# Eight-core feed-forward, linear attention, feed-forward block: contiguous input layouts, eight products fewer, and a new instruction order

## The chip, the cores and the metric

The kernel runs on all 8 cores of one Trainium2 chip. Each core works on one of eight sequences (1024 tokens of 256 features) and shares nothing with the others. The time of a run is the device time of the slowest core, in microseconds. A core has a matrix engine (PE), a vector engine (DVE), a scalar engine (ACT), a general engine (POOL) and a queue engine (SP) that issues DMA transfers. PE writes to eight banks of PSUM, and the other operands lie in SBUF.

## The reference

```python
x = x + 0.5 * ffn(layernorm(x), w_gate, w_up, w_down)
x = x + attention(layernorm(x), qkv_w, qkv_b, out_w, out_b)
x = x + 0.5 * ffn(layernorm(x), w_gate, w_up, w_down)
# ffn: down(silu(gate(x)) * up(x)), hidden size 768, int32 weights times 1/127
# attention, 16 heads of 16 features, causal and without softmax:
qkv = x @ qkv_w + qkv_b                      # q, k, v
q1, k1 = elu(q) + 1, elu(k) + 1
context = einsum(q1, cumsum(outer(k1, v)))   # over the positions so far
norm = einsum(q1, cumsum(k1))
out = (context / (norm + 1e-6)) @ out_w + out_b
```

## The kernel before, in words

A core treats its tokens as two halves (h = 0, 1) of 512 tokens, each of four tiles (t) of 128 tokens. The program is written out by hand for each engine, as a list of calls in the function `program` of that engine; the engines meet only at semaphores, so the list is the order in which an engine does its work. A copy of the list stands behind a branch on `use_split` (lines 270 to 280), for weights out of range, and isn't executed here.

There are six layer norms (two halves, three of them): `ln_stats` (DVE, L726 to L741) makes mean and variance, `pow_rstd` (POOL, L356) the reciprocal root, `ln_apply` (DVE, L751) the normed `xn`, `transpose_xn` (PE, L1167) turns it in PSUM, `copy_xt` (ACT, L470) writes its upper float16 part `xT`, and `lo_of_xt` (DVE, L760) the lower one.

A feed-forward has 12 steps n (two halves of six tiles of the hidden size), 24 in all. `gate_up(n, 0)` and `gate_up(n, 1)` are four products each (L1143); the scalar engine makes `silu` (L477), the vector engine `gate_times_up` (L771), which writes `h`; ACT rounds it to float16 (`hi_of_h`, L485), POOL makes the rest (`lo_of_h`, L381), and `down(n)` (L1223, eight products) adds to the output. The gate of step n+1 waits for the silu of step n, and the up of step n+1 for the h of step n, since one PSUM bank serves each. After the last `down` of a half, `residual` (DVE, L787) adds to `xr`.

Attention of a half: `project_qk` (four groups of six products) and `project_v` (two of twelve) on PE; `elu_parts` (ACT, L497 to L506), `min_of` (DVE, L798) and `q_or_k` (DVE, L808) for q and k; `v_bank` (DVE, L815) for v; `second_heads` (POOL, L368); `score` and `mask` (PE L1298, DVE L841); `transpose_k`, `key_values`, `states` (PE, PE, and DVE L857, a scan) for the sums of outer products over chunks of 64 tokens; `past` (PE, L1335), which multiplies q by the state before its chunk; `values` (PE, L1353). The norm goes through `scan` (DVE, L828), `head_sums` (POOL, L374), `denominators` (PE, L1371), `reciprocals` and `spread`. `add_b_out` (POOL, L362) adds the output bias to `xr` ahead of the attention output.

The first chunk of a sequence has no past, and before multiplies q with a tile of zeros, `no_state` (L1331 to L1334):

```python
if m:
    before = state[rows, h, f, :, m - 1]
else:
    before = state[rows, 0, f, :, 2 * T - 1] if h else no_state[rows, :]
```

At the start PE does 17 products of zeros (`keep_clock`, L1149), POOL clears two halves of `v_tok` (L348, L349), and DVE makes an identity. SP issues fourteen input transfers, in this order: the first half of x, gate and up weights in two parts, down weights, second half of x, three biases, attention weights. `float16_of` (ACT, L457) and `float16_of_up`, `float16_of_down` (DVE, L941, L946) turn integer weights to float16. `masks` (DVE, L916 to L929) makes the constants of attention.

Of the kernel before, what the change touches and what calls it, by code (L numbers as in the profile page):

```python
# [71 lines left out]
def build(nc, x, w_gate, w_up, w_down, w_qkv, b_cols, b_v, w_out, b_out, out):  # L72
    x_t = x.rearrange("(h t p) e -> h p t e", h=2, p=P)
    out_t = out.rearrange("(h t p) e -> h p t e", h=2, p=P)

    with ExitStack() as ctx:
# [14 lines left out]
        bqk = sb("bqk", [P, 4])  # L91
        minus_bqk = sb("minus_bqk", [P, 4])
        bqk_up = sb("bqk_up", [P, 4])
        bv = sb("bv", [P, E])
        bo = sb("bo", [P, E])
# [66 lines left out]
        no_state = sb("no_state", [P, GROUP])  # L162
# [131 lines left out]
        def _(sp):  # L294
            def load_gate_up(i):
                cols = PARTS[i]
                for j, (dst, src) in enumerate(((wg, w_gate), (wu, w_up))):
                    sp.dma_start(dst[:, :, cols].bitcast(I32),
                                 src[:, cols].rearrange("(k p) n -> p k n", p=P)).then_inc(gate_up_loaded[j][i], 16)

            def load_x(h):
                for i in range(2):
                    sp.dma_start(xin[:, h, 2 * i:2 * i + 2], x_t[h, :, 2 * i:2 * i + 2]).then_inc(x_loaded[h][i], 16)
# [4 lines left out]
            sp.dma_start(wd[:, :, :].bitcast(I32),  # L308
                         w_down.rearrange("(k p) n -> p k n", p=P)).then_inc(w_down_loaded, 16)
            load_x(1)  # L310
            sp.dma_start(bqk[:, :], b_cols).then_inc(biases_loaded, 16)
            sp.dma_start(bv[:, :], b_v.broadcast_to([P, E])).then_inc(biases_loaded, 16)
            sp.dma_start(bo[:, :], b_out.broadcast_to([P, E])).then_inc(biases_loaded, 16)
            for i, (dst, src) in enumerate(((wqkv, w_qkv), (wo, w_out))):
                sp.dma_start(dst[:, :, :], src.rearrange("(k p) n -> p k n", p=P)).then_inc(att_w_loaded[i], 16)

            def program(split, b):
                for h in range(2):
                    for i in range(2):

                        sp.wait_ge(res_done, b * N_DN + (4 + 2 * h + i + 1 + 2))
                        sp.dma_start(out_t[h, :, 2 * i:2 * i + 2], xr[:, h, 2 * i:2 * i + 2]).then_inc(x_stored[h], 16)
# [17 lines left out]
        def _(pool):  # L340
# [51 lines left out]
            def program(split, b):  # L392
# [5 lines left out]
                lo_of_h(split, b, 2)  # L398
                pow_rstd(ln + 2)
                lo_of_h(split, b, 3)  # L400
# [5 lines left out]
                lo_of_h(split, b, 8)  # L406
                add_b_out(b, 0)
                lo_of_h(split, b, 9)
# [7 lines left out]
                add_b_out(b, 1)  # L416
                second_heads(b, 1, 0)
                second_heads(b, 1, 1)
                head_sums(b, 1, 0)
# [1201 lines left out]
```

## Time and profile before

| | |
|---|---|
| median of 3 runs, us | 149.2 (148.41 to 149.5) |
| the profiled execution, us | 148.04 |
| its span on the slowest core (core 0), us | 146.0 |
| spans of the other cores, us | 143.9 to 145.0 |
| PE busy, us (share of the span) | 127.8 (88%) |
| DVE busy | 106.5 (73%) |
| ACT busy | 69.0 (47%) |
| POOL busy | 58.6 (40%) |
| bytes moved by DMA | 6.11 MB, nearly all before 26 us |

The span runs from a core's first instruction to its last, so 2.04 us of the profiled execution lie around it. PE has the most work, and the others hold it up only where it stands idle.

### The profile page before, as it was taken

To read this page: it belongs to the slowest core of one execution; us is meant where nothing else is said; L and a number is where in the kernel's file an instruction comes from. 1 tells how busy PE (TensorE), PEld (TensorE's weight loads), DVE (VectorE), ACT (ScalarE), POOL (GpSimd) and SP (SyncE) were. 2 spreads that over 40 slices of the span, in tenths; PEclk is the share of its full clock that TensorE was granted. 3 is DMA by queue.
4 is the path that set the end of the run, shared out by engine and by line. 5 is a ranking of instruction groups with operands and counts; after the bars stand their busy time and mean duration, and the time that the engine had idled before them with its cause. 6 is when DMAs were issued, how large, how long until landed. Compare 5 with 4: busy or idle time off the path is not lost.

```text
span 146.0 us, 4564 instructions; the slowest of 8 cores (143.9 to 146.0 us)
## 1 busy us (share of the span) xinstructions
PE 127.8 (88%) x1947; PEld 81.1 (56%) x1947; DVE 106.5 (73%) x251; ACT 69.0 (47%) x123; POOL 58.6 (40%) x58
## 2 busy tenths in 40 slices
PE   6947799979979999789998979898979969999970
PEld 2334353646634487564766867695456527565660
DVE  7962698969887389996738977999986886344350
ACT  4065437633538992337479613651318314543510
POOL 8710365335657650236830690200128553063600
PEclk9999999999999999999999999999999999999998
DMA  4699880000000000000000000000000000004004
GB/s 141 157 291 250 184 257 16 4 0 0 0 0 4 2 0 0 0 4 4 7 4 4 4 0 4 4 4 4 0 4 0 4 2 0 4 0 146 0 7 150
DMA packets 5048, 6.11 MB, mean 42 GB/s; under 512 B 416, under 2 KB 4256, under 8 KB 5024
## 3 DMA queue, kind: packets, MB, share of 16 engines
q1 hardware_dynamic: 5024, 5.77, 14.2%
q8 instruction: 17, 0.28, 0.9%
q14 instruction: 7, 0.06, 0.2%
HBM read 4.72 MB, written 1.05 MB: 40 GB/s over the span
## 4 chain that ended last, share of the span: by engine, by line
PE 54%; DVE 14%; issue 11%; POOL 7%; DMA 4%; ACT 4%; SPq 1%; POOLq 0%; DVEq 0%; ACTq 0%
PE ps L1143 29%; PE ps L1223 10%; DMA wu<-w_up 4%; PE ps L1167 4%; PE ps L1298 3%; PE ps L1353 3%; PE ps L1335 3%; DVE stats L726 3%; POOL hT L374 2%; POOL oT L389 2%; DVE scores L841 2%; DVE xr L787 2%; POOL hT L381 2%; DVE h L771 1%; ACT silu L477 1%
## 5 line engine op out<-in xcount | busy, mean ns | idle before, releaser
L381 POOL TENSOR_TENSOR hT<-h,hT 128x512 f16<-128x512 f32 x22 | 26.2, 1193 | 43.3 <-ACT hT L485 43.3
L1143 PE MATMUL ps<-xT,wg 128*128 128x512 f16 (+1 forms) x100 | 24.8, 371 | 2.7 <-ACT xT L470 1.2
L771 DVE SCALAR_TENSOR_TENSOR h<-ps,silu 128x512 f32<-128x512 f32 x24 | 16.5, 688 | 14.1 <-PE ps L1143 5.8
L1143 PE MATMUL ps<-xT,wu 128*128 128x512 f16 (+1 forms) x100 | 24.9, 371 | 1.7 <-DVE h L771 1.6
L477 ACT ACTIVATE silu<-ps 128x512 f32<-128x512 f32 x24 | 14.3, 594 | 24.4 <-PE ps L1143 24.4
L1223 PE MATMUL ps<-wd,hT 128*128 128x256 f16 x192 | 23.6, 273 | 0.0
L1223 PEld LDWEIGHTS ps<-wd,hT 128*128 128x128 f16 x192 | 18.8, 98 | 5.3
L485 ACT ACTIVATE hT<-h 128x512 f16<-128x512 f32 x24 | 14.9, 625 | 14.2 <-DVE h L771 14.1
L1143 PEld LDWEIGHTS ps<-xT,wu 128*128 128x128 f16 x100 | 9.1, 98 | 12.4 <-DVE h L771 3.5
L1143 PEld LDWEIGHTS ps<-xT,wg 128*128 128x128 f16 x100 | 9.3, 98 | 11.7 <-ACT xT L470 1.5
L356 POOL TENSOR_TENSOR rstd<-var_eps,minus_half 128x4 f32<-128x4 f32 (+1 forms) x7 | 6.6, 938 | 15.4 <-DVE var_eps L741 15.4
L1298 PE MATMUL ps<-qz,hT 32*64 32x128 f32 x256 | 10.8, 280 | 1.1 <-DVE scores L841 0.6
L374 POOL TENSOR_TENSOR hT<-hT,kcum 128x512 f32<-128x512 f32 x4 | 6.8, 1709 | 12.0 <-DVE kcum L828 12.0
L1143 PE MATMUL ps<-xT,wqkv 128*128 128x512 f16 x48 | 11.0, 379 | 0.1
L841 DVE TENSOR_TENSOR scores<-ps,causal_sub 128x1024 f32<-128x1024 f32 x8 | 9.7, 1212 | 1.3 <-PE ps L1298 1.3
L1167 PE MATMUL ps<-ident,xn 128*128 128x128 f32 x48 | 7.3, 280 | 3.3 <-DVE xn L751 3.3
L1298 PEld LDWEIGHTS ps<-qz,hT 32*64 32x64 f32 x256 | 6.9, 131 | 4.2 <-issue 2.2
L760 DVE TENSOR_TENSOR xT<-ps,xT 128x512 f16<-128x512 f32 x12 | 7.6, 677 | 2.1 <-ACT xT L470 2.0
L470 ACT ACTIVATE xT<-ps 128x512 f16<-128x512 f32 x12 | 6.8, 592 | 4.9 <-PE ps L1167 4.9
L1167 PEld LDWEIGHTS ps<-ident,xn 128*128 128x128 f32 x48 | 5.2, 140 | 6.2 <-issue 5.2
L1353 PE MATMUL ps<-scores,v_tok 64*32 64x64 f32 x512 | 6.9, 224 | 1.4 <-issue 1.2
L751 DVE TENSOR_SCALAR xn<-xr,mean,rstd 128x256 f32<-128x256 f32 x16 | 7.3, 509 | 1.0 <-POOL rstd L356 1.0
(114 smaller groups left out, 194.0 us busy)
## 6 DMA issues: line engine op xcount, KB each, us to landing
xin<-x SPq DMA_DIRECT2D x4, 256.0 KB, 7.6
out<-xr SPq DMA_DIRECT2D x4, 256.0 KB, 2.5
wd<-w_down SPq DMA_DIRECT2D x1, 768.0 KB, 13.5
wqkv<-w_qkv SPq DMA_DIRECT2D x1, 768.0 KB, 10.2
wg<-w_gate SPq DMA_DIRECT2D x1, 512.0 KB, 8.7
wu<-w_up SPq DMA_DIRECT2D x1, 512.0 KB, 10.6
wg<-w_gate SPq DMA_DIRECT2D x1, 256.0 KB, 6.3
wu<-w_up SPq DMA_DIRECT2D x1, 256.0 KB, 6.5
```

The lines of the kernel that those rows point to most:

```text
L374: nc.gpsimd.tensor_tensor(z[:, h, f, :], qT[:, h, f, :], kcum[:, h, f, :], ALU.mult).then_inc(z_done, 1)
L381: nc.gpsimd.tensor_tensor(hT16[:, s // KF, s % KF, 1, :], h32[:, n % 2, :], hT16[:, s // KF, s % KF, 0, :], ALU.subtract).then_inc(h_lo_do ...
L477: nc.scalar.activation(silu[:, n % 2, :], ps[:, GATE, :], ACT.Silu, scale=W_SCALE / XN_UP).then_inc(silu_done, 1)
L485: nc.scalar.activation(hT16[:, s // KF, s % KF, 0, :], h32[:, n % 2, :], ACT.Copy).then_inc(h_hi_done, 1)
L760: nc.vector.tensor_tensor(xT16[:, h, :, 1, tok], ps[:, XT_BANK[(at - 1) % N_LN] + i, :].rearrange("p (k n) -> p k n", k=KE), xT16[:, h, :, ...
L771: nc.vector.scalar_tensor_tensor(out=h32[:, n % 2, :] if split else hT[:, s // KF, s % KF, :], in0=ps[:, UP, :], scalar=W_SCALE * (H_UP if ...
L841: nc.vector.tensor_tensor(scores[:, n % 3].rearrange("p w g f v q -> p (w g f v) q"), ps[:, SC:SC + 2, :].rearrange("p w (x q) -> p (w x) ...
L1143: last = nc.tensor.matmul(dst, stationary, moving, start=(i == 0), stop=(i == len(terms) - 1))
L1167: last = nc.tensor.transpose(ps[:, XT_BANK[(at - 1) % N_LN] + i, col:col + P], xn[:, t, f * P:f * P + P], ident[:, :])
L1223: last = nc.tensor.matmul(dst, part, (wd16 if split else wd)[:, k, :], start=(k == 0 and r == 0 and t % 2 == 0), stop=(k == KF - 1), skip_ ...
L1298: last = nc.tensor.matmul(ps[a * SUB:a * SUB + SUB, SC + g % 2, col:col + P], kT[rows, n // T, f, at:at + SUB], qz[rows, n // T, f, :, at: ...
L1353: last = nc.tensor.matmul(ps[GROUP * g:GROUP * g + GROUP, NUM + a, col:col + SUB], v_padded(keys, n, 8 * f + 2 * g + v), scores[keys, n % ...
```

## The change

Four things. The host lays x, out and all weights out so that what a partition reads or writes in one transfer is one run: 2 KB for a pair of token tiles (1 KB runs before), 2 KB and 4 KB for the two parts of gate and up, 6 KB for down and for the q, k, v weights, and one array of 2064 bytes per partition for the three biases, which one transfer brings in place of three. The bytes moved are the same but for the biases.

`past` leaves out the products of the first chunk of the first half, and `values(0)` waits for the second chunk's count in place of the first. The two casts of gate and up that stood ahead of `program` on ACT stand in it as its first statements.

Each engine's list has a new order. The branch's copy has an order of its own, which isn't executed.

```diff
             def load_gate_up(i):
                 cols = PARTS[i]
                 for j, (dst, src) in enumerate(((wg, w_gate), (wu, w_up))):
-                    sp.dma_start(dst[:, :, cols].bitcast(I32),
-                                 src[:, cols].rearrange("(k p) n -> p k n", p=P)).then_inc(gate_up_loaded[j][i], 16)
+                    sp.dma_start(dst[:, :, cols].bitcast(I32), src[i]).then_inc(gate_up_loaded[j][i], 16)
...
             load_x(1)
-            sp.dma_start(bqk[:, :], b_cols).then_inc(biases_loaded, 16)
-            sp.dma_start(bv[:, :], b_v.broadcast_to([P, E])).then_inc(biases_loaded, 16)
-            sp.dma_start(bo[:, :], b_out.broadcast_to([P, E])).then_inc(biases_loaded, 16)
...
+            sp.dma_start(bias[:, :], biases).then_inc(biases_loaded, 16)
...
             def past(b, h, c):
...
                         at = c * P + a * SUB
                         m = 2 * c + a
+                        if h == 0 and m == 0:
+
+                            continue
+                        first = f == 0 and c == (1 if h == 0 and a == 0 else 0)
...
             def values(b, n, f):
...
-                    pe.wait_ge(past_done, b * N_CH + n + 1)
+                    pe.wait_ge(past_done, b * N_CH + max(n + 1, 2))
...
             def program(split, b):
                 ln = b * N_LN
+                if split:
+                    masks()
                 ln_stats(xin[:, 0], ln + 1, 0, x_loaded[0])
...
+                gate_times_up(split, b, 0)
                 if split:
                     float16_of_up()
-                gate_times_up(split, b, 0)
```

The places where the order matters most for what follows. On DVE, at the start of the program, before (`ident` is the identity, `stats` to `var_eps` are `ln_stats` of the first pair of token tiles):

```order
L912 TENSOR_SCALAR ident<-iota,index 128x128
L726 BN_STATS stats<-xin 128x6 x2
L732 TENSOR_TENSOR mean<-stats 128x2
L733 TENSOR_TENSOR gap<-stats 128x2
L734 SCALAR_TENSOR_TENSOR dev<-stats 128x2
L737 TENSOR_SCALAR mean<-mean 128x2
```

and of the change:

```order
L1056 TENSOR_SCALAR ident<-iota,index 128x128
L1060 TENSOR_TENSOR index_sub<-in_quad,quad_sub 128x1
L1061 TENSOR_SCALAR parity<-in_quad 128x1
L1064 TENSOR_SCALAR causal_sub<-iota,index_sub 128x64
L1065 SCALAR_TENSOR_TENSOR head<-quad,parity 128x1
L1069 TENSOR_SCALAR head_sel<-iota,head 128x32 x2
L1071 MEMSET resume 128x512
L1073 MEMSET resume 128x64
L870 BN_STATS stats<-xin 128x6 x2
```

The constants of attention (`masks`) moved from behind step 4 of the first feed-forward to the front of the first layer norm.

On POOL, around the first half of attention, before (`hT<-h,hT` is `lo_of_h`, `xr<-xr,bo` is `add_b_out`, `qz` is `second_heads`, `hT<-hT,kcum` is `head_sums`):

```order
L381 TENSOR_TENSOR hT<-h,hT 128x512
L362 TENSOR_TENSOR xr<-xr,bo 128x1024
L381 TENSOR_TENSOR hT<-h,hT 128x512 x3
L368 TENSOR_TENSOR qz<-hT,parity 128x512 x2
L356 TENSOR_TENSOR rstd<-var_eps,minus_half 128x4
L374 TENSOR_TENSOR hT<-hT,kcum 128x512 x2
L362 TENSOR_TENSOR xr<-xr,bo 128x1024
```

and of the change:

```order
L374 TENSOR_TENSOR hT<-h,hT 128x512 x3
L361 TENSOR_TENSOR qz<-hT,parity 128x512 x2
L374 TENSOR_TENSOR hT<-h,hT 128x512
L355 TENSOR_TENSOR xr<-xr,bias 128x1024
L349 TENSOR_TENSOR rstd<-var_eps,minus_half 128x4
L355 TENSOR_TENSOR xr<-xr,bias 128x1024
L367 TENSOR_TENSOR hT<-hT,kcum 128x512 x3
```

The first bias addition moved from steps 8 and 9 of the feed-forward to behind step 11, and the second from behind the two `head_sums` of the first half to ahead of them.

On PE, the same stretch, before (from the projections on; `wqkv,xT` is `project_v`, `wd,hT` is `down`, `qz,hT` is `score`, `hT,state` is `past`, `hT,head_sel` is `denominators`):

```order
L1143 MATMUL ps<-xT,wqkv 128x512 x24
L1223 MATMUL ps<-wd,hT 128x256 x32
L1143 MATMUL ps<-wqkv,xT 128x256 x12
L1298 MATMUL ps<-qz,hT 64x128 x8
L1143 MATMUL ps<-wqkv,xT 128x256 x12
L1298 MATMUL ps<-qz,hT 64x128 x8
L1276 MATMUL ps<-ident,hT 128x128 x8
...
L1335 MATMUL ps<-hT,state 32x64 x52
L1298 MATMUL ps<-qz,hT 64x128 x8
L1371 MATMUL ps<-hT,head_sel 32x128 x8
```

and of the change:

```order
L1399 MATMUL ps<-xT,wqkv 128x512 x18
L1399 MATMUL ps<-wqkv,xT 128x256 x12
L1399 MATMUL ps<-xT,wqkv 128x512 x6
L1399 MATMUL ps<-wqkv,xT 128x256 x12
L1479 MATMUL ps<-wd,hT 128x256 x16
L1532 MATMUL ps<-ident,hT 128x128 x8
L1554 MATMUL ps<-qz,hT 64x128 x16
...
L1628 MATMUL ps<-hT,head_sel 32x128 x8
L1554 MATMUL ps<-qz,hT 64x128 x8
L1592 MATMUL ps<-hT,state 32x64 x56
```

Steps 8 and 9 of `down` moved ahead of the projections, the transposes of k ahead of the first scores, and `denominators` of the first half ahead of `past`. On DVE, in this stretch, `v_bank` moved from behind the fourth layer norm's statistics to between the parts of q and k, a check of weights (`largest`, L954) to behind step 11, and the rest of the checks later by some steps; on ACT, `copy_den` moved ahead of the q and k parts of the second half.

## Rows read from the trace of the kernel before

**Rows 1.** The slowest core's page and the cores' spans.
```profile
span 146.0 us, 4564 instructions; the slowest of 8 cores (143.9 to 146.0 us)
PE 127.8 (88%) x1947; PEld 81.1 (56%) x1947; DVE 106.5 (73%) x251; ACT 69.0 (47%) x123; POOL 58.6 (40%) x58
```
**Rows 2.** Stages of core 0: length, busy PE, PEld, DVE, ACT, POOL, clock, DMA, GB/s.
```profile
10.70:25.00 14.30, 12.24 (x69) 6.19 (x69) 9.48 (x20) 7.17 (x11) 5.64 (x5) 1.00 0.72 187
...
60.00:74.00 14.00, 12.81 (x491) 9.26 (x494) 11.65 (x17) 7.52 (x15) 6.76 (x4) 1.00 0.02 4
...
121.00:142.00 21.00, 20.62 (x141) 13.68 (x140) 9.30 (x15) 9.35 (x16) 6.95 (x6) 1.00 0.08 27
```
**Rows 3.** Timeline of the start: start, length, engine, operation, idle before it.
```profile
3.52 1.88 POOL L349 MEMSET v_tok<- 128x2048 f32 x1
...
4.72 0.71 DVE L737 TENSOR_SCALAR mean<-mean 128x2 f32<-128x2 f32 x1
...
5.54 0.75 DVE L726 BATCH_NORM_STATS2 stats<-xin 128x6 f32<-128x256 f32 x2
...
7.00 0.73 DVE L751 TENSOR_SCALAR xn<-xin,mean,rstd 128x256 f32<-128x256 f32 x2
...
10.70 0.60 PE L1143 MATMUL ps<-xT,wg 128*128 128x256 f16 x4 [1.24 <-ACT xT L470]
```
**Rows 4.** DVE timeline: the mask constants' last parts and what follows them.
```profile
26.32 0.25 DVE L920 TENSOR_SCALAR causal_sub<-iota,index_sub 128x64 f32<-128x64 f32 x1
...
26.68 1.35 DVE L925 TENSOR_SCALAR head_sel<-iota,head 128x32 f32<-128x32 f32 x2
28.08 0.48 DVE L927 MEMSET resume<- 128x512 f32 x1
28.67 0.65 DVE L760 TENSOR_TENSOR xT<-ps,xT 128x512 f16<-128x512 f32 x1
```
**Rows 5.** Timeline, core 0: what waits between steps 1 and 6.
```profile
13.92 0.69 DVE L941 CAST wu<-wu 128x1024 f16<-128x1024 int32 x1 [2.73 <-DMA wu<-w_up]
...
15.27 1.04 PE L1143 MATMUL ps<-xT,wu 128*128 128x512 f16 x4 [1.38 <-DVE h L771]
...
30.02 1.02 PE L1143 MATMUL ps<-xT,wg 128*128 128x512 f16 x4 [1.08 <-issue]
```
**Rows 6.** DVE and POOL timelines, in attention: pairs that overlap.
```profile
51.46 0.99 DVE L808 TENSOR_TENSOR hT<-elu_e,elu_r 128x512 f32<-128x512 f32 x1 [0.68 <-ACT elu_e L506]
...
54.45 0.69 DVE L808 TENSOR_TENSOR hT<-elu_e,elu_r 128x512 f32<-128x512 f32 x1 [0.35 <-ACT elu_e L506]
...
66.85 1.20 DVE L857 TENSOR_TENSOR_SCAN state<-resume,kv 128x512 f32<-128x512 f32 x1
...
50.86 1.04 POOL L368 TENSOR_TENSOR qz<-hT,parity 128x512 f32<-128x512 f32 x1 [0.64 <-DVE hT L808]
...
67.00 2.11 POOL L374 TENSOR_TENSOR hT<-hT,kcum 128x512 f32<-128x512 f32 x1 [2.16 <-DVE kcum L828]
69.07 2.37 POOL L362 TENSOR_TENSOR xr<-xr,bo 128x1024 f32<-128x1024 f32 x1
```
**Rows 7.** PE timeline: transposes of k, first chunk of `past`.
```profile
59.42 1.29 PE L1276 MATMUL ps<-ident,hT 128*128 128x128 f32 x8 [0.49 <-DVE v_tok L815]
...
69.22 0.31 PE L1335 MATMUL ps<-hT,no_state 32*32 32x64 f32 x8
...
120.44 1.21 PE L1167 MATMUL ps<-ident,xn 128*128 128x128 f32 x8 [1.10 <-DVE xn L751]
```
**Rows 8.** Core 6 at its end, in the columns of rows 2.
```profile
140.00:142.00 2.00, 0.49 (x5) 0.20 (x2) 1.29 (x2) 0.00 (x0) 0.00 (x0) 1.00 0.18 57
...
143.00:144.00 1.00, 0.00 (x0) 0.00 (x0) 0.00 (x0) 0.00 (x0) 0.00 (x0) 0.52 0.46 139
```
**Rows 9.** Timeline of core 0: 17 products of zeros; weight loads among them.
```profile
1.32 5.78 PE L1149 MATMUL ps<-zeros 128*128 128x512 f16 x17 [1.32 <-POOL zeros L343]
...
5.14 1.47 PEld L1149 LDWEIGHTS ps<-zeros 128*128 128x128 f16 x7 [0.28 <-issue]
```

More of the change, by code:

```diff
@@ L406, in program, with program_again @@
                 lo_of_h(split, b, 8)
-                add_b_out(b, 0)
+                lo_of_h(split, b, 9)
+                lo_of_h(split, b, 10)
+                second_heads(b, 0, 0)
+                second_heads(b, 0, 1)
+                lo_of_h(split, b, 11)
+                add_b_out(b, 0)
+                pow_rstd(ln + 4)
+                add_b_out(b, 1)
+                head_sums(b, 0, 0)
+                head_sums(b, 0, 1)
+                head_sums(b, 1, 0)
+                second_heads(b, 1, 0)
+                lo_of_o(split, b, 0)
+                lo_of_o(split, b, 1)
+                lo_of_o(split, b, 2)
+                lo_of_o(split, b, 3)
+                second_heads(b, 1, 1)
+                head_sums(b, 1, 1)
+                pow_rstd(ln + 5)
+                lo_of_h(split, b, 12)
+                lo_of_o(split, b, 4)
+                lo_of_o(split, b, 5)
+                lo_of_h(split, b, 13)
+                lo_of_o(split, b, 6)
+                lo_of_o(split, b, 7)
+                lo_of_h(split, b, 14)
+                pow_rstd(ln + 6)
+                lo_of_h(split, b, 15)
+                lo_of_h(split, b, 16)
+                lo_of_h(split, b, 18)
+                lo_of_h(split, b, 19)
+                lo_of_h(split, b, 20)
+                lo_of_h(split, b, 21)
+                lo_of_h(split, b, 22)
+                if split:
+                    choice.append(decision(pool))
+            def program_again(split, b):
+                ln = b * N_LN
+                pow_rstd(ln + 1, 0)
+                pow_rstd(ln + 1, 1)
+                lo_of_h(split, b, 0)
+                pow_rstd(ln + 2)
+                lo_of_h(split, b, 1)
+                lo_of_h(split, b, 2)
+                lo_of_h(split, b, 3)
+                lo_of_h(split, b, 4)
+                lo_of_h(split, b, 5)
+                lo_of_h(split, b, 6)
+                pow_rstd(ln + 3)
+                lo_of_h(split, b, 7)
+                lo_of_h(split, b, 8)
                 lo_of_h(split, b, 9)
@@ L1067, in program @@
                 normalise(split, b, 3)
+                scan(b, 1, 1)
                 v_bank(split, b, 1, 0)
-                mask(b, 4)
                 v_bank(split, b, 1, 1)
@@ L1328, in past @@
                         m = 2 * c + a
+                        if h == 0 and m == 0:
+                            continue
+                        first = f == 0 and c == (1 if h == 0 and a == 0 else 0)
                         for g in range(4):
                             rows = slice(GROUP * g, GROUP * g + GROUP)
[L1331 to L1334 removed]
+                            before = state[rows, h, f, :, m - 1] if m else state[rows, 0, f, :, 2 * T - 1]
                             last = nc.tensor.matmul(ps[rows, NUM + a, c * P + f * SUB:c * P + f * SUB + SUB],
                                                     before, qT[rows, h, f, at:at + SUB],
[L1337 removed]
+                                                    start=first, stop=False, skip_group_check=True)
                 last.then_inc(past_done, 1)
@@ L1619 @@
     r = run_bass_kernel_spmd(nc, in_maps, core_ids=list(range(CORES)))
-    return np.stack([r.results[core]["out"] for core in range(CORES)])
+    got = np.stack([r.results[core]["out"] for core in range(CORES)])
+    return got.transpose(0, 1, 3, 2, 4).reshape(CORES, L, E)
```

680 lines of the change are left out of this document (523 added, 157 removed).

## Prediction

> **What bounds the kernel now.** The page comes first: the slowest core spans 146.0 us, and PE is busy for 127.8 of them, 88% [rows 1]. No other engine comes near, so a gain has to come out of the 18.2 us in which PE stands idle, and a loss adds to them. Of its products the change takes away very few. Next I read the stages, to see where those idle times lie: 2.1 us between 10.7 and 25 (14.30 less 12.24), 1.2 between 60 and 74, and 0.4 between 121 and 142 [rows 2]. The last feed-forward is bound by PE alone. The start and attention are bound by waits, and there the new order decides.
>
> Third come the timelines. Before the first feed-forward product at 10.70 PE only does products of zeros and transposes [rows 3]. From there to the up products of step 6, which begin 0.86 us after the gate's at 30.02, the largest waits are 1.38 us, because DVE casts the up weights ahead of h(0) and got them from DMA at 13.92, and 1.08 us, in which the second half's `xT` is late [rows 5]. In attention DVE and POOL follow each other closely, and there one more thing is to be read. Some DVE operations last as long as POOL is busy: the sum for q takes 0.99 us at 51.46, beside a POOL operation from 50.86 to 51.90, and 0.69 us alone at 54.45. In the other direction, a POOL product that begins at 67.00 takes 2.11 us, 1.05 of them beside a DVE scan from 66.85 to 68.05 [rows 6]; without these it is about as long as the addition's 2.37 for twice the elements. So the two hold each other up whole operation by whole operation, where both read SBUF. The Trainium skill ("SBUF — State Buffer", section "SBUF: two separate sides") calls the pair of ports that they share an exclusive lock, held for the whole instruction; these rows agree.
>
> **The start: +1.7 us.** `masks` now stands ahead of the first statistics. The small operation on `mean` took 0.71 us, from 4.72 to 5.43, while POOL was clearing `v_tok` until 5.40 [rows 3]; `causal_sub`, of the same kind, will wait for that end too. From its start at 26.32 to the next operation at 28.67 went 2.35 us, but 1.35 of them were two small `head_sel` operations, where a larger one of the kind takes 0.25 [rows 4]; I take 1.15 of it as waiting for POOL, and 1.2 remain. So the statistics begin at 5.4 + 1.2 = 6.6. Those of one pair take from 5.54 to 7.00, 1.46 us; two pairs, 2.9: `xn` begins at 9.5 and not at 7.00. In before 3.7 us went from there to the first product, with PE idle for 1.24 of them because ACT was still casting weights [rows 3]; the casts will be done, and I take 2.9: 12.4 for 10.70, **+1.7**.
>
> **Steps 0 to 6: -3.65 us.** Between 10.70 and the end of the gate of step 6 (30.88) lie 20.2 us. PE's own work there is 13 groups of gate or up at 0.86 us (30.88 less 30.02), 4 `down`, twice the products of half the columns and so as long, and 8 transposes, 1.2 [rows 7]: about 15.9, so 4.3 us are waits. In the new order the cast of the up weights stands behind h(0) and meets a weight that landed long ago, the constants no longer stand in front of the second half's `xT`, and `down` 0 to 3 stand further behind the steps whose low parts they need. Going through the list with these durations I find 0.65 us of waits left. Net of the start, PE is 1.95 ahead at that point; a better place of steps 7 to 11 and of `down` 8 and 9, **-0.5**.
>
> **What the DMA layouts save is in there.** Whole runs bring weights in sooner, but no engine waits for one any more: the constants cover x and gate, the h(0) of step 0 covers up. If the layouts did nothing, the up weights of core 0 would land at 13.9 again, and would be wanted at about 15.3. The output goes out at the end in half as many pieces; I take 0 to 0.3 us, and count 0. The casts at the head of the list are where they were.
>
> **Leaving out the first chunk: -0.1 to -0.3 us.** Its eight products stand in four short groups, 8 records in 0.31 us with the tail of the last, a start every 0.03 [rows 7]: 16 records, 0.26. It lies behind the state's scan, and is counted in the next term.
>
> **Attention, first half: +4.5 us.** After the parts of q and k POOL now does the bias addition, 2.37 us long [rows 6], and DVE has the sum for the last k still to do. By the list POOL takes it up at about the time when the third sum ends, so the fourth waits some 1.7 us, then takes 0.69. `transpose_k`, which in before started at 59.42 after a wait of 0.49 [rows 7], needs it, and so does the rest of DVE's chain: residual, statistics, mask. That is up to 2.0 us on PE. Then the second addition stands ahead of both `head_sums`, becomes ready together with the first `scan`, waits for it (1.2), and holds the second scan for another 1.1. The two products of `head_sums` and the scan for `states` (1.20) then take turns, and `denominators`, now ahead of `past`, waits for the second one, at best 1.3 after the scan. By the list `past` ends at 74.7 in the worst order of these turns, against 71.9 in before for the same content: from 2.45 ahead to 2.8 behind, 5.3. If POOL and DVE meet nowhere, it ends at 69.9, a loss of 0.5. The rows with a meeting are the nearest: I take **+4.5**, not the full 5.3 since the turns at the end may fall the other way, which gives back 1.2.
>
> **From there to the last feed-forward: -2.5 us.** `v_bank` and `values` run behind one another with fewer gaps, the checks of weights stand behind what PE waits for, and the layer norm of the second half in front of its feed-forward, where PE waits 1.10 us for `xn` [rows 7], has two `down` more behind it and waits some 0.5. The last feed-forward gives nothing: 0.4 idle [rows 2].
>
> **The clock: +1.5 us.** The 17 products of zeros start at 1.32, a load every 0.43 us until 5.14, then seven in 1.47 [rows 9]: 512 columns at 1.2 GHz, then at 2.4, after 3.8 us. At the end of core 6 PE's last product lies before 140.5, and the granted clock of 143 to 144 is 0.52, the lower level [rows 8]: it fell some 2.6 us after. In the new order PE has nothing but transposes from 7.1 (1.32 and 5.78 [rows 9]) to 12.4, 5.3 us. If the clock falls there, the next 3.8 us or so run at half speed, which costs up to half of it, 1.9, and 2.3 on a core that takes longer; some of that lies in waits that are there anyway. The ends: 0 and 2.3. I take 1.5, nearer to the fall. The Trainium skill ("TensorE: Matmul & The Clock Gate", "Part 4: PE-mode transpose") says that transposes don't count as PE's activity in the same way; by that rule the fall comes, and by its opposite the term is 0. No row before shows transposes alone for so long.
>
> **The sum.** 1.7 - 3.65 - 0.5 + 4.5 - 2.5 + 1.5 = +1.05 on the profiled execution's 148.04: 149.1. That execution lies 0.8% below the median of 149.2 of the runs, whose own scatter is as large; part of it should be the landing of weights, which the change takes off the path, so I add nothing.
>
> **Rivals.** First, faster: DVE and POOL don't meet where I laid them. It hangs on one thing, whether the fourth sum of q and k is through before the bias addition starts; if it is, and the second addition doesn't hold the scan, the attention term is 0.5 and not 4.5: 145.1, and 143.6 without the fall of the clock as well. For it speaks that a shift of 1 us of either engine undoes a meeting; against it, that POOL has nothing else to do at that point. Second, slower: the full price of both, 5.3 and 2.3: 150.7, and more where a core pays another turn. For it speaks the time is the slowest of eight cores; against it, the clock didn't fall in the 3.6 us from 7.1 to 10.7 of before. Third, only the clock decides: with the attention term as taken and no fall, 147.6; with the fall in full, 149.9. Fourth, the layouts are the gain: if the first x tile or the weights bounded the start on every core, whole runs would give 1 to 2 us there, 147 to 148; but in core 0 the statistics began at 5.54 because of DVE's own queue and not of x.
>
> **How the numbers follow.** My forecast, 149.1, within 1.5 us, and with it the third rival: 0.42. The faster rivals, first and fourth: 0.32. Slower: 0.26. The range goes from 145.2 to 151.4, which takes in the faster rival with the fall, and the slower with half a microsecond more. A measurement of this kernel tells 1% from no change, so faster is below 147.7, slower above 150.7: 0.32, 0.40, and 0.28, as a little of the forecast's own spread lies above.
>
> **What would show it.** Right: the first feed-forward product after 12 us; a granted clock below 1 between 9 and 17 us on some cores; PE's waits from there to step 6 below 1 us; the fourth q and k sum longer than 1.5 us beside the bias addition; `transpose_k` waiting for it by over 1 us; more idle PE between 60 and 74 than the 1.2 of before. Wrong: first product before 11.5; a clock of 1.00 throughout; no DVE operation stretched in that stretch. If the clock is full and the sums are short, the faster rival has it. If everything to step 6 is as said and the time is still below 147, the attention term was mis-sized.

## The result, and the profile after

The changed kernel takes 152.97 us (152.6 to 153.34) where the kernel before, run beside it, takes 149.16: a ratio of 1.026 (1.022 to 1.031). It is slower, and outside my range of 145.2 to 151.4. Its profiled execution took 153.0 us, 4.96 more than the 148.04 that I made the sum against.

The page of the slowest core, core 2 (as [rows 1]; slices of 3.8 us in tenths):

```profile
span 150.6 us, 4529 instructions; the slowest of 8 cores (148.9 to 150.6 us)
PE 134.4 (89%) x1931; PEld 84.6 (56%) x1931; DVE 110.1 (73%) x250; ACT 68.9 (46%) x123; POOL 60.4 (40%) x58
PE   6928999899999995999999999879999988999970
PEclk9975899999999999555999999999999999999998
```

PE does 16 products fewer and is busy 6.6 us longer. The clock row says why: it fell twice, at the start, as I had feared, and once more in attention, from 61 to 71 us on this core, which isn't in my sum. By stages (columns of [rows 2]):

```profile
10.00:25.00 15.00, 14.16 (x70) 7.92 (x71) 8.84 (x16) 7.20 (x12) 4.60 (x5) 0.78 0.60 196
55.00:75.00 20.00, 17.78 (x335) 11.99 (x336) 17.63 (x30) 7.17 (x16) 12.53 (x7) 0.74 0.01 2
```

The start, DVE and then PE (to set beside [rows 3]; `issue` in brackets is idle time that nothing in the profile is seen to end):

```profile
3.73 1.72 DVE L1064 TENSOR_SCALAR causal_sub<-iota,index_sub 128x64 f32<-128x64 f32 x1
...
6.52 0.37 DVE L870 BATCH_NORM_STATS2 stats<-xin 128x6 f32<-128x256 f32 x1
...
9.39 0.73 DVE L895 TENSOR_SCALAR xn<-xin,mean,rstd 128x256 f32<-128x256 f32 x2
```

```profile
10.26 2.03 PE L1423 MATMUL ps<-ident,xn 128*128 128x128 f32 x8 [2.69 <-DVE xn L895]
12.81 1.01 PE L1399 MATMUL ps<-xT,wg 128*128 128x256 f16 x4 [0.51 <-issue]
13.61 1.06 PE L1399 MATMUL ps<-xT,wu 128*128 128x256 f16 x4
...
31.64 1.03 PE L1399 MATMUL ps<-xT,wg 128*128 128x512 f16 x4
```

`causal_sub` waits for POOL until 5.45, the statistics begin at 6.52, `xn` at 9.39; I had 6.6 and 9.5. The first gate stands at 12.81 (12.35 on six cores), and four products of 256 columns start every 0.86 us, the pace of 1.2 GHz. The last row is the gate of step 6. The granted clock was down to half from 9.7 us on this core, before its first transpose, when PE had stood idle since 7.58; on the others it fell between 10.3 and 12.3.

Attention, first half: DVE, POOL and PE (to set beside [rows 6, 7]):

```profile
57.29 2.17 DVE L952 TENSOR_TENSOR hT<-elu_e,elu_r 128x512 f32<-128x512 f32 x1
...
68.42 1.38 DVE L972 TENSOR_TENSOR_SCAN kcum<-ones,hT 128x512 f32<-128x512 f32 x1
```

```profile
56.11 2.80 POOL L355 TENSOR_TENSOR xr<-xr,bias 128x1024 f32<-128x1024 f32 x1
...
65.50 3.21 POOL L355 TENSOR_TENSOR xr<-xr,bias 128x1024 f32<-128x1024 f32 x1 [1.49 <-DVE xn L895]
68.66 4.44 POOL L367 TENSOR_TENSOR hT<-hT,kcum 128x512 f32<-128x512 f32 x2
```

```profile
59.52 1.09 PE L1532 MATMUL ps<-ident,hT 128*128 128x128 f32 x8 [1.76 <-DVE hT L952]
...
68.65 3.94 PE L1399 MATMUL ps<-xT,wqkv 128*128 128x512 f16 x12
72.52 0.67 PE L1554 MATMUL ps<-qz,hT 32*64 32x128 f32 x16
73.16 0.64 PE L1628 MATMUL ps<-hT,head_sel 128*32 128x128 f32 x16
...
76.21 0.67 PE L1554 MATMUL ps<-qz,hT 32*64 32x128 f32 x16
```

The overlaps are where I laid them: the fourth sum takes 2.17 us beside the first bias addition, the second addition holds both `head_sums` back to 68.66, they end at 73.10, and the denominators follow at 73.16. `past` ends at 76.2; I had 74.7. Cores 5 and 7 did the same work and kept their clock until 72 us, and gained nothing by it: their denominators start at 72.5, those of the others at 72.6 to 73.2. Core 5 stood still for POOL instead:

```profile
70.36 0.67 PE L1554 MATMUL ps<-qz,hT 32*64 32x128 f32 x16 [0.32 <-DVE scores L985]
72.55 0.65 PE L1628 MATMUL ps<-hT,head_sel 128*32 128x128 f32 x16 [1.52 <-POOL hT L367]
```

And the rest, three waits of PE:

```profile
95.31 0.67 PE L1554 MATMUL ps<-qz,hT 32*64 32x128 f32 x16 [0.57 <-DVE scores L985]
...
101.13 0.70 PE L1592 MATMUL ps<-hT,state 32*32 32x64 f32 x27 [0.81 <-issue]
...
124.97 1.21 PE L1423 MATMUL ps<-ident,xn 128*128 128x128 f32 x8 [1.37 <-DVE xn L895]
```

### The profile page after: what moved, and what is told of

Read it like the earlier page. It is cut to its first block, busy times and chain, and to the rows that moved or that the text cites. A ratio compares the mean times of both kernels' runs of the same rounds, so it can differ in the third digit from the quotient of the medians.

```text
span 150.6 us, 4529 instructions; the slowest of 8 cores (148.9 to 150.6 us)
## 1 busy us (share of the span) xinstructions
PE 134.4 (89%) x1931; PEld 84.6 (56%) x1931; DVE 110.1 (73%) x250; ACT 68.9 (46%) x123; POOL 60.4 (40%) x58
## 4 chain that ended last, share of the span: by engine, by line
PE 66%; DVE 23%; issue 5%; POOL 2%; ACT 0%; DVEq 0%; ACTq 0%
PE ps L1399 37%; PE ps L1479 9%; PE ps L1423 6%; PE ps L1554 5%; DVE stats L870 4%; PE ps L1610 4%; DVE xn L895 3%; PE ps L1592 3%; POOL rstd L349 2%; DVE h L915 2%; DVE hT L952 2%; DVE xr L931 2%; DVE mean L876 1%; PE ps L1638 1%; DVE causal_sub L1064 1%
## 5 line engine op out<-in xcount | busy, mean ns | idle before, releaser
L374 POOL TENSOR_TENSOR hT<-h,hT 128x512 f16<-128x512 f32 x22 | 25.7, 1169 | 47.9 <-ACT hT L528 47.9
L1399 PE MATMUL ps<-xT,wg 128*128 128x512 f16 (+1 forms) x100 | 25.8, 383 | 0.6 <-issue 0.5
L1399 PE MATMUL ps<-xT,wu 128*128 128x512 f16 (+1 forms) x100 | 25.8, 383 | 0.3 <-issue 0.2
L528 ACT ACTIVATE hT<-h 128x512 f16<-128x512 f32 x24 | 15.0, 625 | 11.6 <-DVE h L915 11.6
L1423 PE MATMUL ps<-ident,xn 128*128 128x128 f32 x48 | 8.9, 331 | 5.0 <-DVE xn L895 4.9
L1554 PE MATMUL ps<-qz,hT 32*64 32x128 f32 x256 | 12.3, 312 | 1.1 <-DVE scores L985 0.9
L1399 PE MATMUL ps<-xT,wqkv 128*128 128x512 f16 x48 | 12.4, 408 | 0.2 <-issue 0.2
L1423 PEld LDWEIGHTS ps<-ident,xn 128*128 128x128 f32 x48 | 6.4, 167 | 8.3 <-issue 7.6
L1554 PEld LDWEIGHTS ps<-qz,hT 32*64 32x64 f32 x256 | 7.8, 147 | 4.3 <-issue 2.3
L952 DVE TENSOR_TENSOR hT<-elu_e,elu_r 128x512 f32<-128x512 f32 x8 | 7.9, 993 | 1.4 <-ACT elu_e L549 1.4
L895 DVE TENSOR_SCALAR xn<-xr,mean,rstd 128x256 f32<-128x256 f32 x16 | 8.0, 562 | 1.0 <-POOL rstd L349 1.0
```

The costliest lines, as they stand in the source:

```text
L374: nc.gpsimd.tensor_tensor(hT16[:, s // KF, s % KF, 1, :], h32[:, n % 2, :], hT16[:, s // KF, s % KF, 0, :], ALU.subtract).then_inc(h_lo_do ...
L528: nc.scalar.activation(hT16[:, s // KF, s % KF, 0, :], h32[:, n % 2, :], ACT.Copy).then_inc(h_hi_done, 1)
L895: last = nc.vector.tensor_scalar(xn[:, t, :], src[:, t, :], mean[:, t:t + 1], rstd[:, t:t + 1], ALU.subtract, ALU.mult)
L952: nc.vector.tensor_tensor(dst, elu_e[:, j % 2, :], elu_r[:, j % 2, :], ALU.add).then_inc(kq_done, 1)
L1399: last = nc.tensor.matmul(dst, stationary, moving, start=(i == 0), stop=(i == len(terms) - 1))
L1423: last = nc.tensor.transpose(ps[:, XT_BANK[(at - 1) % N_LN] + i, col:col + P], xn[:, t, f * P:f * P + P], ident[:, :])
```

## The experiments

Ratios are to the kernel before, measured beside each run, with 95% intervals; the changed kernel is 1.026. My theory was that the constants at the start and the two bias additions were the whole loss. Its first rival was the new order as such, its second that transfers decide.

**Each move taken back, and the layouts alone.** In e1 only the constants go back:

```diff
-                if split:
-                    masks()
                 ln_stats(xin[:, 0], ln + 1, 0, x_loaded[0])
...
                 ln_apply(xin[:, 1], ln + 2, 1)
+                if split:
+                    masks()
```

> The changed kernel, with the constants' group on VectorE back where it stood (behind the second half's normalisation, ahead of its low parts); nothing else. Theory (the constants at the start make the first product late, and PE's long stretch with nothing but transposes then lets its clock fall): the first feed-forward product comes at 10.5 to 11.0 us instead of 12.4 to 12.8, no granted clock of half speed before 20 us, and the time falls from 153.0 by 1.5 to 3.0 us, to 150.0 to 151.5; of the two slow stretches in the clock the one in attention stays. Rival (the start has slack, and what counts is attention): the first products come earlier, but the time moves by less than 0.5 us.

In e2 only the bias additions, in e3 both:

```diff
                 lo_of_h(split, b, 8)
+                add_b_out(b, 0)
...
                 lo_of_h(split, b, 11)
-                add_b_out(b, 0)
                 pow_rstd(ln + 4)
-                add_b_out(b, 1)
                 head_sums(b, 0, 0)
                 head_sums(b, 0, 1)
+                add_b_out(b, 1)
```

> The changed kernel, with GpSimd's two additions of the output bias back where they stood: the first behind the low part of step 8, the second behind both sums over the heads. Theory (the addition holds up VectorE's fourth sum of q and k, PE then waits for the transposes of k, and in that wait and the small products behind it its clock falls): the fourth sum takes 0.7 us and not 2.2, PE's wait ahead of the transposes of k falls from 1.76 us to under 0.7, no half-speed clock between 55 and 75 us, and the time falls by 2.5 to 4.5 us, to 148.5 to 150.5. Rival (the new order of PE alone, with the transposes of k, the scores and the products over keys in one piece, lets the clock fall): the wait gets shorter but the clock is still at its lower level between 60 and 72 us, and the time falls by under 1.2 us.

> Both of these at once: constants and bias additions back in their old places, all else of the change kept. Theory (these two moves are the whole loss): both gains add up, 4 to 7 us, so 146.5 to 149.0, at or below the kernel before; the granted clock is full from the first product to the end. Rival (a third cause in the new order): the time stays above 150.5 with one of the two slow stretches of the clock still there.

e4 has the four lists of the kernel before in the changed kernel.

> The kernel before's order on all four engines, with the host layouts, the single transfer of biases and the left-out products of the empty past. Theory (the layouts and the products are worth nothing or little, since no engine waits for a transfer): 148.2 to 149.5, the same as before within 1%. Rival (the layouts are a gain that the order gives away): 146.0 to 147.8.

Measured: e1 1.012 (1.005 to 1.020), e2 1.037 (1.030 to 1.044), e3 1.020 (1.013 to 1.028), e4 0.993 (0.988 to 0.998). So the constants cost some 1.4%, 2.0 us, as expected. The layouts, with the single bias transfer and the products left out, gain about 0.7%, 1 us, where I had counted 0 for the layouts and up to 0.3 for the products: the cast of the up weights starts at 12.15 on core 0 of e4 and at 13.92 in [rows 5], and PE's 1.38 us of waiting there is gone. And my theory of the bias additions fell: putting them back was no help. Core 0 of e2, DVE, POOL, PE:

```profile
43.61 3.53 DVE L853 SCALAR_TENSOR_TENSOR wqkv<-wqkv 128x1536 f16<-128x1536 f32 x1
```

```profile
43.17 2.35 POOL L355 TENSOR_TENSOR xr<-xr,bias 128x1024 f32<-128x1024 f32 x1 [0.87 <-DVE xn L895]
45.48 2.67 POOL L374 TENSOR_TENSOR hT<-h,hT 128x512 f16<-128x512 f32 x1
```

```profile
47.79 1.04 PE L1399 MATMUL ps<-xT,wu 128*128 128x512 f16 x4 [1.28 <-DVE h L915]
```

The wait for `transpose_k` shrank from 1.76 to 0.27, but in the new list the addition's old place lies beside DVE's cast of attention weights, which takes 3.53 us instead of some 1.75, and PE waits 1.28 and 0.88 us there. The same pair met at another point.

**The lists cut in two**, ahead of the first projection of q. h1 has the new order up to there (constants and bias additions in their old places) and the old one behind it, h2 the reverse.

> The lists of all four engines cut at one point, ahead of the first projection of q: the first feed-forward in the new order (with the constants back in their old place), everything behind it in the order of the kernel before; layouts as changed. Theory (the new order of attention is what loses): as fast as the old order with new layouts (0.993) or up to 1 us faster, since steps 0 to 11 wait less: 0.985 to 0.995. Rival (the new order of the first feed-forward loses, and attention only inherits its lateness): 1.004 to 1.012.

> The opposite cut: the first feed-forward in the old order, everything from the first projection of q on in the new one; layouts as changed, constants in the old place. Theory (the new order of attention loses): the fall of the clock in attention is there, ratio 1.010 to 1.020, like e1 or above. Rival: 0.990 to 1.000.

Measured: h1 1.013 (1.007 to 1.018), h2 1.011 (1.000 to 1.022). Against e4's 0.993 each half of the new order loses some 2%, and e1, which has both, no more than either: the losses hide one another. h1 is no clean test of its head, since it has e2's collision (a cast of 3.53 us). h2 is telling: it has no wait at all ahead of `transpose_k`, yet every core's clock falls in attention, from 61 to 63 us on, behind a wait of 1.18 us for the scores (core 0). So the fall doesn't need the wait for the transposes. In the old list projections of q and v stand between the first scores, in the new one transposes, scores and `key_values` follow one another. That this is what makes the difference isn't shown: in h1, with the old order in attention and a wait of 0.96 us ahead of `transpose_k`, the clock fell too on three cores of eight, and they took 1.9 us longer up to the end of `past` than the other five.

**Zeros in the idle stretches.** k1 puts 15 wide products of zeros into three waits of e1; k2 puts 13 more at the start of the changed kernel:

```diff
-WARM = 17
+WARM = 30
```

> The kernel with the constants back in their place (run e1), and 15 products of zeros (128 by 512, no result used) put into PE's waits in attention's first half: 7 ahead of the transposes of k (where it waits 1.77 us), 5 ahead of the scores of chunk 1 (1.18), 3 ahead of the second half's projection (0.86); at 0.21 us each they take 1.5, 1.1 and 0.6 us. Theory (idle time and small products let the clock fall there, and the fall costs time): no granted clock of half speed between 55 and 80 us on most cores, and 1.0 to 2.0 us less than e1, so a ratio of 0.999 to 1.006 against the kernel before. Rival (PE waits for others in that stretch, so a slower PE costs nothing, or the zeros themselves delay as much): within 0.4 us of e1, 1.010 to 1.015.

> The changed kernel with 30 products of zeros at the start instead of 17, which fill the 3.3 us that PE stood idle between the last of them and the first transposes; nothing else. Theory (that idle stretch is what lets the clock fall under the first feed-forward products): the first product still at 12.3 us, but 0.86 us less for each two groups that ran at half speed, no half-speed stretch before 20 us, and 1.0 to 1.9 us less than the changed kernel, so 1.013 to 1.020 against the kernel before. Rival (what follows has slack, or transposes alone let it fall): less than 0.5 us, 1.023 or above.

Measured: 1.056 (1.044 to 1.068) and 1.057 (1.047 to 1.066), so k1 is 4% slower than e1, and k2 3% slower than the changed kernel. No theory had this. In k2 the first part went as expected: no fall at the start, the first four products every 0.43 us, `transpose_k` at 57.74 (core 2) and not 59.52. What came later was new. PE of k2's core 2:

```profile
101.18 0.84 PE L1592 MATMUL ps<-hT,state 32*32 32x64 f32 x40 [0.97 <-issue]
...
104.71 0.45 PE L1554 MATMUL ps<-qz,hT 32*64 32x128 f32 x8 [0.92 <-issue]
...
114.41 0.81 PE L1399 MATMUL ps<-xT,wu 128*128 128x512 f16 x3 [1.32 <-issue]
```

The gap that stood behind product 101 of `past` (27 were left) stands behind 88 (40 left), exactly 13 earlier, and there are more and longer ones. Nothing that the profile shows releases PE there, which points to its own instructions. p1 tests that alone, with 13 products of 16 columns, in the idle stretch:

```diff
                 keep_clock(NUM, WARM)
+                step_code(13)
```

> The changed kernel with 13 more products of zeros of 16 columns each on PE, behind the 17 at the start, in its idle stretch of over 2.5 us; they take some 0.2 us there and delay nothing. In run k2, which had 13 more products (of 512 columns), all later gaps of PE with no releaser moved 13 products forward in its list (the gap inside the second half's products with the state behind 88 products, and behind 101 without them) and grew from about 1 us to over 3. Theory (PE's instructions arrive in pieces, the gaps stand at the pieces' ends, and how long they are depends on which products stand there): the gap behind the 88th product again, 2.5 to 4 us of gaps behind 55 us, and 2 to 3.5 us more than the changed kernel: 1.038 to 1.052 against the kernel before. Rival (k2's loss came from what the wide zeros did to the clock): the same as the changed kernel, 1.022 to 1.031.

> Run e4 with the same 13 small products behind the 17 at the start. Theory (where the pieces of PE's instructions end matters in any order): gaps without a releaser behind 55 us change from 0.8 us by more than 0.5 us, the time by as much, to either side: outside 0.990 to 0.996. Rival (in the old order the products are mixed enough for pieces to arrive in time wherever they end): within 0.3% of e4.

Measured: p1 1.059 (1.052 to 1.066), 4.2 us more than the changed kernel for 0.47 us of work in an idle stretch; e4p, the same 13 in the old order, 0.990 (0.983 to 0.997), no difference to e4. (By the ratios p1's loss is 3.3%, 4.9 us; 4.2 is the difference of the medians. It is more than the theory's 3.5 us.) Core 2 of p1:

```profile
6.55 0.47 PE L1410 MATMUL ps<-zeros 128*128 128x16 f16 x13
10.26 0.63 PE L1428 MATMUL ps<-ident,xn 128*128 128x128 f32 x4 [3.24 <-DVE xn L895]
...
101.30 0.84 PE L1597 MATMUL ps<-hT,state 32*32 32x64 f32 x40 [0.70 <-issue]
...
105.10 0.45 PE L1559 MATMUL ps<-qz,hT 32*64 32x128 f32 x8 [1.20 <-issue]
...
114.80 0.81 PE L1399 MATMUL ps<-xT,wu 128*128 128x512 f16 x3 [1.32 <-issue]
```

From one gap to the next PE does 127 products (96.99 to 101.30), 128 (to 105.10) and 253 (to 114.80), so the gaps stand one or two blocks of 128 apart, but for a missing record or two. The page's DMA rows of the changed kernel show how code arrives, 17 packets for 0.28 MB, 16 KB each:

```profile
q8 instruction: 17, 0.28, 0.8%
```

The Trainium skill ("Runtime: NRT & Kernel Launch", section "Instruction fetch mechanics") has blocks of 16 KB, 256 instructions; a product here is two instructions, so 128 products a block. By that page fetching is hidden behind the pace of issue. In this kernel the measurement decides against it. On core 2 of p1 16 KB arrive at 94.5, 99.0, 102.5 and 112.3 us, each with no other transfer near it, and PE goes on 2.2 to 2.6 us behind each of them, at 96.99, 101.30, 105.10 and 114.80. All 14 such gaps of cores 0, 2 and 3 end 2.2 to 2.7 us behind an arrival, and the next arrival comes 1.0 to 2.0 us after PE has gone on. One such round takes 3.3 to 3.8 us (101.30 to 105.10 on core 2), and 128 products of `past` only 2.2, at 17 ns each: PE outruns the supply.

k3 therefore adds 128 products at the start, 8 wide and 120 small, so that all later blocks end where they did; k4 does the same in the three waits of e1.

> The changed kernel with 128 more products of zeros in PE's idle stretch at the start, 8 of 512 columns (0.21 us each) and 120 of 16 columns: the stretch is filled, and, if PE's instructions arrive in pieces of 128 products' worth (13 of them moved the gaps by 13 products), all later pieces end where they end in the changed kernel. Theory (the idle start lets the clock fall at a price of its own, and k2 lost only by where the pieces end): the gap behind the 101st product with the state, as in the changed kernel, no half speed before 20 us, and 1.0 to 2.0 us less than it: 1.012 to 1.020. Rival (more products lose by themselves, wherever the pieces end): above 1.035, as in k2.

> Run e1 with 128 products of zeros in PE's three waits in attention's first half: 4 wide and 48 small ahead of the transposes of k (a wait of 1.77 us), 2 and 38 ahead of the scores of chunk 1 (1.18), 1 and 35 ahead of the projection (0.86). Theory (the half speed there is PE's own price for too little work, about 1.5 to 2.5 us by the cores that had it and those that hadn't in e3 and h1): half speed at most on few cores, 0.5 to 2.0 us less than e1's 1.012, so 0.999 to 1.009. Rival (small products let the clock fall whatever is in the waits, or the fill delays what it stands ahead of): 1.010 to 1.025.

Measured: k3 1.038 (1.031 to 1.044), k4 1.015 (1.007 to 1.022). In k3 the gap is back behind product 101, so the count of 128 holds. Its time lies in the range of its rival, that more products lose by themselves, and the run can't price the first fall: the small products took 3.15 us, 26 ns each, the first gate came at 13.8 to 14.8, and on four cores the clock fell all the same, at the end of the small products or in the transposes right behind them, with PE at work without a break. In k4 the clock is full in attention on six cores, and the time is that of e1: the half speed there had cost nothing, because POOL was late as well. k1 fills the same waits with 15 products, k4 with 128, and k1's loss of 4% isn't there in k4. Core 0 of k4, core 0 of b2 (next) and core 1 of k5 (below):

```profile
69.66 0.64 PE L1633 MATMUL ps<-hT,head_sel 128*32 128x128 f32 x16 [1.21 <-POOL hT L367]
...
70.83 1.39 PE L1597 MATMUL ps<-hT,state 32*32 32x64 f32 x74
```

```profile
55.12 1.09 PE L1532 MATMUL ps<-ident,hT 128*128 128x128 f32 x8 [0.27 <-DVE hT L952]
...
63.71 4.67 PE L1399 MATMUL ps<-xT,wqkv 128*128 128x512 f16 x12
...
70.08 1.95 PE L1592 MATMUL ps<-hT,state 32*32 32x64 f32 x112
```

```profile
55.22 1.09 PE L1537 MATMUL ps<-ident,hT 128*128 128x128 f32 x8
...
63.58 2.75 PE L1399 MATMUL ps<-xT,wqkv 128*128 128x512 f16 x12 [0.26 <-DVE xT L904]
...
68.03 1.95 PE L1597 MATMUL ps<-hT,state 32*32 32x64 f32 x112
```

**Both causes in attention.** b2 is e1 with both bias additions behind `head_sums(b, 0, 1)`; k5 is b2 with 128 products of zeros in PE's waits.

> Run e1 with both additions of the output bias on GpSimd behind the sums over the heads, so that neither stands beside VectorE's sums of q and k, nor beside its cast of attention weights as in e2. Theory (the addition's overlap with VectorE is what makes PE wait 1.77 us for the transposes of k): that wait at 0.3 us or less, no new wait ahead of it, and 1.0 to 3.0 us less than e1: 0.993 to 1.005. Rival (PE is held by another chain 1 us later anyway, that for the scores or for the second half's xT): within 0.5 us of e1.

> Run b2 (the bias additions late) with 128 products of zeros, 3 wide and 125 small, in PE's waits from the start to the second half's projection, of which 2 wide and 26 small in the wait of 1.17 us for the scores. From the first transposes of k to the products with the state PE took 14.9 us in e1, where the clock fell and GpSimd's chain was late too, 14.7 in k4, where only the chain was late, 15.0 in b2, where only the clock fell, and 12.8 on the one core of e3 where neither was. Theory (each of the two alone is enough to hold PE, and only both away bring it back): full clock on most cores, 12.6 to 13.4 us there, and 1.0 to 2.5 us less than b2: 0.992 to 1.002. Rival (there is a third chain at 14.7 us): 14.4 us or more, and within 0.5 us of b2.

Measured: b2 1.009 (1.005 to 1.013), k5 0.996 (0.991 to 1.000). From `transpose_k` to `past` b2 takes 15.0 us with the clock down (the projection 4.67 us for 2.75), k4 14.7 with the clock up and POOL late, k5 12.8. Each alone holds PE; k5 has neither, and is 2 us faster than b2 although it computes 128 products more.

**The constants in the old order, and a faster kernel.** m4 is e4 with the constants in front. v2 is e4 with the constants behind the product of step 5, where DVE waited 1.34 us, and the third norm's transposes behind the gate of step 10:

```diff
                 gate_times_up(split, b, 5)
+                if split:
+                    masks()
...
-                transpose_xn(split, ln + 3, 0)
                 gate_up(split, b, 10, 0)
+                transpose_xn(split, ln + 3, 0)
```

> Run e4 (the old order with the new layouts) with the constants' group moved ahead of the first statistics, which is that one part of the change alone. Theory (it delays the first product to about 12.3 us and lets the clock fall under it): the half-speed stretch before 17 us on all cores, gates of steps 0 to 1 at 0.86 us per four products of 256 columns, and against 0.993 of e4 1.0 to 2.2% more: 1.003 to 1.015. Rival (PE later waits for that group at 28 us anyway, 1.08 us, so most of the move is free): under 1.000.

> Run e4 with two moves: the constants' group behind the product of gate and up of step 5, where VectorE waits 1.34 us for ScalarE (it stood ahead of the second half's low parts, for which PE waits 1.08 us), and PE's first transposes of the third layer norm behind the gate of step 10, where PE waited 0.96 us for them. Theory (these waits are on the path): 1.5 to 2.0 us less than e4, a ratio of 0.980 to 0.986, faster than both kernels. Rival (the time goes into the next wait, that for v_tok or for the low parts of the output): 0.990 or more.

> Run v2 (0.987) with the first addition of the output bias behind the sums over the heads as well. Theory (VectorE's cast of attention weights is no longer stretched by it): PE's wait of 0.83 us at 47 us for step 11 goes, 0.3 to 1.0 us less than v2: 0.980 to 0.985. Rival (the addition then meets the scan or the mask, which are on the path to the products with the past): 0.987 or more.

> The kernel of v3 once more in more rounds, since its first runs gave no ratio: the profile there shows the wait of 0.83 us at 47 us gone, and the median core's last product at 138.7 us, where v2 had 139.2. Theory: 0.980 to 0.987, at or below v2's 0.987. Rival (the slowest core keeps a fall of the clock that v2 doesn't have): 0.988 to 0.996.

Measured: m4 1.002 (0.999 to 1.005), 0.9% or 1.3 us over e4; v2 0.987 (0.984 to 0.991), faster than both kernels; v3, whose runs gave no ratio, and v3b are one kernel, v2 with the first bias addition late: 0.995 (0.991 to 0.998). In m4 the first gate is late by 2 us and at half speed, and PE's wait at step 6 (1.08 us, [rows 5]) is gone: a part of the move pays for itself, and the time lies between the theory's range and the rival's. v2 gained 0.6%, 0.8 us, on e4, about half of what I expected, and their intervals touch: the waits of 1.08 and 0.96 us became 0 and 0.25, and a new one of 0.82 us stands at 45.7 for h of step 11. v3b took that one away and lost more: on three cores the clock falls in attention, as in no core of v2.

## Why the prediction was wrong, point by point

- **The start, +1.7**: held. Against 10.70 [rows 3] it is +1.65 on six cores and +2.1 on the slowest, whose transposes ran at half speed.
- **Steps 0 to 6, -3.65**: too large. The gate of step 6 starts at 31.64; before it was 30.02. By my terms it should have started at 29.6 (30.02 + 1.7 - 3.65 + 1.5). Of the 2.1 us missing, 0.87 is `down(4)`, which the new list has ahead of that gate and I counted as behind it: work done earlier, no gain. 0.4 is the later start on this core, and the clock cost 1.4 from there on, 0.1 less than I had. The other 0.8 is in this term: k2, at full clock, takes 17.4 us from its first gate to that of step 6 (12.44 to 29.85 on core 2), where my terms with `down(4)` make 16.6. The wait for `xn` is the 0.64 us that I had left; another 0.4 stands ahead of the fifth group, behind the first silu, and some groups start up to 0.2 late. In before I had taken all that lay beyond PE's bare work for waits, 4.3 us, and its rows list only 2.95 (0.25, 1.38, 0.24 and 1.08).
- **The clock, +1.5**: the fall came, on all cores. k2, without it, reaches `transpose_k` 0.5 to 1.8 us earlier, core by core, and 1.8 on core 2. The reason was only in part the one I gave: k2 has the same transposes, with the idle stretch ahead of them filled, and keeps its clock on every core. So these transposes alone don't bring it down; what PE does ahead of them counts too.
- **The layouts, 0**: wrong for the old order (1 us, e4), where the rival that named them would have been right. In the changed kernel the late start covers them, as I argued, since no wait for a cast is left in its first steps; no run has the new order with the old layouts, so this isn't shown.
- **Attention, +4.5**: the mechanism was there, row by row, and `past` ended 4.9 us later than before, with the denominators (0.57) done by then. But I took the overlaps for the only cause. b2 shows that they aren't: without them the clock falls and takes their place. The rows with which I argued about the clock were of idle stretches; that it falls also in a stretch of transposes and small products with short waits was not in them, and no term or rival had it. Nor did my sign hold that PE would stand idle for more than 1.2 us between 60 and 74: on core 2 it did for 0.5, being at half speed and so at work.
- **From there to the end, -2.5**: this step failed. From the end of `past` to PE's last product the changed kernel takes 69.75 us, the one before 70.34, 0.57 of it denominators: no gain. The waits that I saw go went (0.89 us for the output's low parts), but 0.57 for the scores and 1.37 in place of 1.10 for `xn` came. By the timelines PE's waits for others fell from 3.1 to 2.1 us where I had counted 2.5, its gaps without a releaser grew from 1.2 to 1.5, and some 0.5 us more went into the products themselves, which I can put on no single row. I costed what the move removes and not what stands next in line.

The sum up to `past` was 1.7 - 3.65 - 0.5 + 4.5 + 1.5 = 3.55 us, measured 4.3 (4.9 less 0.57). So 0.8 of the 3.9 us that I missed lie there, 2.5 in the rest, and 0.6 behind the last product and around the span. The forecast of "no change" hung on gains that I had read off the list without a row for each.

By the runs the loss divides otherwise than in my sum. From e4 (0.993) to the changed kernel (1.026) it is 3.3%, 4.9 us: 2.0 for the constants (e1), 2.5 for the two causes in attention together (e1 less k5), and 0.4 for the rest of the new order (k5 less e4), which is within the noise, as e1's interval alone is 2 us wide.

The slower rival, 150.7, named the right sign by the right places, but with full prices for both it was still 2.3 us short, the same missing -2.5.

## What to carry to other kernels

Two causes that cover each other show no gain when either is taken away; before giving one up, take both. Count a gain only where the next waiter behind the removed wait is known to be early. And before a PE order with long runs of small products is judged, shift its code by a dozen cheap products: if the time moves by per cents, what one measures is where blocks of code end.

## What the runs showed of the hardware

- PE waits for its own instructions in runs of small products: gaps without a releaser of 0.2 to 2.0 us (after, p1, k1, k2), 127 to 128 products or twice that apart, which moved by 13 when 13 products were put in front and came back with 128. In p1 each ends 2.2 to 2.7 us behind an arrival of 16 KB. In the new order the shift of 13 cost 4.2 us, in the old nothing measurable. The gaps alone grew from 1.6 to 4.3 us on core 0 (summed from its timeline); the rest came with them, as on cores 4 and 6 of p1 the clock fell once more.
- PE's clock fell to 1.2 GHz for 6 to 7 us in attention, with PE at work in most of the time before, on transposes and products 32 columns or rows wide with waits of up to 1.2 us among them, on all cores of h2 and on seven of eight in e3. It isn't settled by the order alone: cores 5 and 7 of the changed kernel kept it there, and three cores of h1 lost it in the old order. Core 3 of e3, which kept it, took 12.8 us from `transpose_k` to `past`, the others 14.6 to 15.4.
- Small products of zeros (16 columns) start every 26 ns. The Trainium skill ("TensorE: Matmul & The Clock Gate", section "Wait — 56ns, not 53.3ns?") gives a floor of about 25 ns between starts however small a product is; k3's 120 in 3.15 us agree. The products of `past`, 32 rows by 32 columns each, start every 17 ns (112 in 1.95 us), so there the measurement goes below it.
- The clock also fell with PE at work without a break: in k3 on cores 3, 4, 5 and 7, at 11.6 to 12.3 us, at the end of the 120 products of 16 columns or in the transposes right behind them.
- A move that ends one overlap of POOL and DVE makes another: in e2 the cast, 0.44 us behind the addition's start, took 3.53 us for its 1.75, and the POOL operation behind it 2.67 us for 1.16.
